# State-space loop of a Mamba block: scan decays in PSUM, feeds per state, B and C in one bank each

**Profiler page.** One profiled execution on the slowest core, in us unless ns is written; L12 is line 12 of the kernel. 1 busy time (PEld: TensorE's weight loads), 2 busy tenths in 40 slices (PEclk: granted clock), 3 DMA queues, 4 the chain that ended last, 5 costly groups with the idle time before them and its releaser, 6 DMA issues. The chain is left out here.

```text
span 939.9 us, 7908 instructions; the slowest of 8 cores (930.7 to 939.9 us)
## 1 busy us (share of the span) xinstructions
PE 587.1 (62%) x2269; PEld 323.0 (34%) x2269; DVE 710.4 (76%) x972; ACT 379.1 (40%) x820; POOL 380.0 (40%) x211
## 2 busy tenths in 40 slices
PE   4000001799847679975767576756576567988977
PEld 2000000546634237742324232422242223465455
DVE  4998995245467956669997999699959994853953
ACT  3300000445418324284407541753166423854863
POOL 0335200124303610037763676367725871940940
PEclk8555555788967779977778777878977778999999
DMA  3980000000000000000000000000000000000000
GB/s 86 275 252 0 0 3 1 0 1 1 2 12 0 1 0 1 0 12 0 0 1 12 0 1 0 12 0 1 0 11 1 0 0 1 1 1 1 1 1 12
DMA packets 14159, 16.53 MB, mean 18 GB/s; under 512 B 7370, under 2 KB 10404, under 8 KB 13604
## 3 DMA queue, kind: packets, MB, share of 16 engines
q1 hardware_dynamic: 13108, 15.86, 6.1%
q10 hardware_dynamic: 1008, 0.17, 0.1%
HBM read 15.68 MB, written 0.26 MB: 17 GB/s over the span
## 5 line engine op out<-in xcount | busy, mean ns | idle before, releaser
L727 POOL TENSOR_TENSOR m_hs<-m_hs,m_cb 128x1024 f32<-128x1024 f32 x67 | 212.9, 3192 | 104.2 <-DVE m_hs L661 104.2
L661 DVE TENSOR_TENSOR_SCAN m_hs<-m_dA,m_inp 128x1024 f32<-128x1024 f32 x72 | 224.2, 3148 | 0.3
L444 PE MATMUL m_bank<-m_hs,w_c_ident 128*128 128x512 f32 x268 | 163.3, 764 | 35.2 <-POOL m_hs L727 35.2
L547 ACT ACTIVATE m_dA<-m_delta,m_decay 128x510 f32<-128x510 f32 x144 | 94.2, 711 | 38.0 <-DVE m_hs L661 33.1
L444 PEld LDWEIGHTS m_bank<-m_hs,w_c_ident 128*128 128x128 f32 x268 | 66.6, 252 | 120.5 <-issue 68.0
L2118 PE MATMUL p_tps<-w_c_ident,p_h 128*32 128x128 f32 x4 | 1.0, 415 | 144.0 <-DVE p_h L2188 144.0
L428 PE MATMUL m_bank<-m_bc,sel 96*128 96x512 bf16 x72 | 28.9, 494 | 95.7 <-DVE m_inp L652 81.6
L652 DVE TENSOR_TENSOR m_inp<-m_bank,m_du 128x1024 f32<-128x1024 f32 x72 | 84.1, 1202 | 0.2
L555 ACT ACTIVATE m_cb<-m_bank 128x1024 f32<-128x1024 f32 x36 | 36.8, 1021 | 89.9 <-POOL m_hs L727 66.8
L2112 ACT ACTIVATE p_ht<-p_tps 32x512 f32<-32x512 f32 x1 | 0.6, 587 | 130.2 <-PE p_tps L2118 130.2
L2118 PEld LDWEIGHTS p_tps<-w_c_ident,p_h 128*32 128x32 f32 x4 | 0.4, 129 | 145.2 <-DVE p_h L2188 145.1
(11 more groups left out here) (387 smaller groups left out, 1430.5 us busy)
## 6 DMA issues: line engine op xcount, KB each, us to landing
w_m_in_w<-in_m_in_w SPq DMA_DIRECT2D x5, 256.0 KB
m_hs<-in_m_tap_rows SPq DMA_DIRECT2D x5, 256.0 KB, 2.7
w_c_pos<-in_c_pos SPq DMA_DIRECT2D x1, 1024.0 KB
w_moe_gate<-in_moe_gate SPq DMA_DIRECT2D x1, 1024.0 KB
w_moe_up<-in_moe_up SPq DMA_DIRECT2D x1, 1024.0 KB
w_moe_down<-in_moe_down SPq DMA_DIRECT2D x1, 1024.0 KB
w_l_qkw<-in_l_qkw SPq DMA_DIRECT2D x2, 512.0 KB, 6.5
w_l_rw<-in_l_rw SPq DMA_DIRECT2D x2, 512.0 KB, 6.9
```

The costliest lines, as they stand in the source:

```text
L444: mm = nc.tensor.matmul(y_ps[:, h, :], C.ident[:], hs[:, c % 2, h, s, :], start=False, stop=c == CS[-1 - h] and s == 1)
L547: a = nc.scalar.activation(by_sequence(dA[:, c % 2, h, s, :])[:, :, 1:], by_sequence(delta[:, h, :])[:, :, 1:], ACT.Exp, scale=decay[:, h, ...
L661: nc.vector.tensor_tensor_scan(hs[:, c % 2, h].rearrange("p s t -> p (s t)"), dA[:, c % 2, h].rearrange("p s t -> p (s t)"), inp[:, h].rea ...
L727: nc.gpsimd.tensor_tensor(hs[:, c % 2, h], hs[:, c % 2, h], cb[:, c % 2], ALU.mult)\
```

**Starting point.**

| what | value |
|---|---|
| time, median of 3 runs | 943.89 us (940.68 to 943.91) |
| profiled execution, slowest core (span) | 939.9 us |
| VectorE busy | 710.4 us (76%) |
| TensorE matmul busy | 587.1 us (62%) |
| ScalarE busy | 379.1 us (40%) |
| GpSimd busy | 380.0 us (40%) |
| L661 scan, VectorE, x72 | 224.2 us, mean 3148 ns |
| L652 feed, VectorE, x72 | 84.1 us, mean 1202 ns |
| L727 states x C, GpSimd, x67 | 212.9 us, mean 3192 ns; idle before it 104.2 us |
| L444 y added up, TensorE, x268 | 163.3 us, mean 764 ns |
| L547 decays, ScalarE, x144 | 94.2 us, mean 711 ns |
| L555 copy of C, ScalarE, x36 | 36.8 us, mean 1021 ns |
| mean granted TensorE clock of the cores | 0.784 to 0.874 |

**Computes.**

```python
delta = softplus(dt @ dtw + dtb)          # 2 sequences x 256 tokens x 256 channels
A = -exp(A_log)                            # channels x states
def step(h, inp):
    d_t, b_t, c_t, u_t = inp
    dA = exp(d_t[..., None] * A)
    h = dA * h + (d_t * u_t)[..., None] * b_t[:, None, :]
    y = einsum('bdn,bn->bd', h, c_t)
    return h, y
y = scan(step) + u * D
y = y * silu(z)
return y @ ow
```

**Patch.** The decays get one buffer for each half in PSUM (banks 2 and 3 for half 0, 6 and 7 for half 1) in place of two for each half in SBUF, so the exponentials of pass c+1 wait for the scan of pass c. A feed now makes one state for both halves instead of both states of one half, into one of two buffers; feeds of the next pass stand between the scans. B has bank 0 and C bank 1, one state at a time (at the first pass B has both, at the last pass C has both), and C is copied one state at a time. The last multiply by C reads PSUM. `du` is made wholly on VectorE, and the zeros at the start of each sequence in `dA` are written by VectorE instead of GpSimd.

```diff
-        dA, hs = (sb(f"{name}_{k}", [P, 2, H, 2, T]) for k in ("dA", "hs"))
-        inp = sb(f"{name}_inp", [P, H, 2, T])
+        hs, inp = (sb(f"{name}_{k}", [P, 2, H, 2, T]) for k in ("hs", "inp"))
...
-        b_ps, c_ps, y_ps, o_ps, rank_ps = banks[:, 0:2, :], banks[:, 2:4, :], banks[:, 4:6, :], banks[:, 6, :], banks[:, 7, :]
+        y_ps, o_ps, rank_ps = banks[:, 4:6, :], banks[:, 0, :], banks[:, 7, :]
+        dA = [banks[:, 2:4, :], banks[:, 6:8, :]]
+
+        def b_ps(c, s):
+            return banks[:, s if c == 0 else 0, :]
+
+        def c_ps(c, s):
+            return banks[:, s if c == CS[-1] else 1, :]
...
-            def make_b(c):
+            def make_b(c, s):
 
                 if c:
-                    pe.wait_ge(fed.sem, fed.at((c - 1, H - 1)))
+                    pe.wait_ge(fed.sem, fed.at((c, 0) if s else (c - 1, 1)))
+                nc.tensor.matmul(b_ps(c, s), sel[:, 2 * c + s, :], bc[:], start=True, stop=True)\
+                    .then_inc(b_made.sem, b_made.step((c, s)))
...
-            make_b(0)
-            make_c(0)
+            make_b(0, 0)
+            make_b(0, 1)
             for h in HS:
                 nc.tensor.matmul(y_ps[:, h, :], skip_w[:, h, :], u[:, h, :], start=True, stop=False)
+            make_c(0, 0)
+            make_b(1, 0)
+            make_c(0, 1)
             for c in CS:
                 if c + 1 in CS:
-                    make_b(c + 1)
-                    make_c(c + 1)
+                    make_b(c + 1, 1)
+                    if c + 1 != CS[-1]:
+                        make_c(c + 1, 0)
                 if c:
-                    add_up(c - 1)
-            add_up(CS[-1])
+                    add_up(c - 1, 1)
+                if c + 2 in CS:
+                    make_b(c + 2, 0)
+                    make_c(c + 1, 1)
+                elif c + 1 in CS:
+                    make_c(c + 1, 0)
+                    make_c(c + 1, 1)
+                add_up(c, 0)
...
             def decays(c, h):
-                if c >= 2:
-                    act.wait_ge(scanned.sem, scanned.at((c - 2, h)))
+                if c:
+                    act.wait_ge(scanned.sem, scanned.at((c - 1, h)))
                 for s in range(2):
-                    a = nc.scalar.activation(by_sequence(dA[:, c % 2, h, s, :])[:, :, 1:], by_sequence(delta[:, h, :])[:, :, 1:],
+                    a = nc.scalar.activation(by_sequence(dA[h][:, s, :])[:, :, 1:], by_sequence(delta[:, h, :])[:, :, 1:],
                                              ACT.Exp, scale=decay[:, h, 2 * c + s:2 * c + s + 1])
...
-            def feed(c, h):
-                dve.wait_ge(b_made.sem, b_made.at(c))
-                if c:
-                    dve.wait_ge(scanned.sem, scanned.at((c - 1, h)))
-                nc.vector.tensor_tensor(inp[:, h], b_ps[:], du[:, h:h + 1, :].to_broadcast([P, 2, T]), ALU.mult)\
-                    .then_inc(fed.sem, fed.step((c, h)))
+            def feed(c, s):
+                dve.wait_ge(b_made.sem, b_made.at((c, s)))
+                if c >= 2:
+                    dve.wait_ge(scanned.sem, scanned.at((c - 2, H - 1)))
+                nc.vector.tensor_tensor(inp[:, c % 2, :, s, :], b_ps(c, s).unsqueeze(1).to_broadcast([P, H, T]), du[:], ALU.mult)\
+                    .then_inc(fed.sem, fed.step((c, s)))
 
             def scan(c, h):
-                dve.wait_ge(fed.sem, fed.at((c, h)))
+                dve.wait_ge(fed.sem, fed.at((c, 1)))
                 dve.wait_ge(decayed.sem, decayed.at((c, h)))
                 if c >= 2:
 
                     dve.wait_ge(y_summed.sem, y_summed.at((c - 2, h)))
-                nc.vector.tensor_tensor_scan(hs[:, c % 2, h].rearrange("p s t -> p (s t)"), dA[:, c % 2, h].rearrange("p s t -> p (s t)"),
-                                             inp[:, h].rearrange("p s t -> p (s t)"), 0.0, ALU.mult, ALU.add)\
+                nc.vector.tensor_tensor_scan(hs[:, c % 2, h].rearrange("p s t -> p (s t)"), dA[h].rearrange("p s t -> p (s t)"),
+                                             inp[:, c % 2, h].rearrange("p s t -> p (s t)"), 0.0, ALU.mult, ALU.add)\
                     .then_inc(scanned.sem, scanned.step((c, h)))
...
+            feed(0, 0)
+            feed(0, 1)
             for c in CS:
-                if c == 0:
-                    for h in HS:
-                        feed(0, h)
-                        scan(0, h)
-                else:
-                    for h in HS:
-                        feed(c, h)
-                    for h in HS:
-                        scan(c, h)
+                for h in HS:
+                    if h or c == 0:
+                        if c + 1 in CS:
+                            feed(c + 1, h)
+                    scan(c, h)
+                    if h and c + 2 in CS:
+                        feed(c + 2, 0)
...
-            nc.vector.tensor_tensor(last, last, cb[:, c % 2], ALU.mult).then_inc(last_weighed.sem, last_weighed.step("step"))
+            nc.vector.tensor_tensor(last, last, banks[:, 0:2, :], ALU.mult).then_inc(last_weighed.sem, last_weighed.step("step"))
```

More of the change, by code:

```diff
@@ L314, in mamba @@
         conv, prod = room(hs[:, 0, 0], BATCH, H, SEQ), room(hs[:, 0, 1], K, SEQ)
-        mag, pos = room(inp[:, 0], BATCH, H, SEQ), room(inp[:, 1], BATCH, H, SEQ)
+        mag, pos = room(inp[:, 1, 0], BATCH, H, SEQ), room(inp[:, 1, 1], BATCH, H, SEQ)
         banks = ps(f"{name}_bank", [P, 8, 512])
         bank = banks[:].rearrange("p (b c) t -> p b c t", b=BATCH)
-        b_ps, c_ps, y_ps, o_ps, rank_ps = banks[:, 0:2, :], banks[:, 2:4, :], banks[:, 4:6, :], banks[:, 6, :], banks[:, 7, :]
+        y_ps, o_ps, rank_ps = banks[:, 4:6, :], banks[:, 0, :], banks[:, 7, :]
[4 more added lines that the diff above has]
+            return banks[:, s if c == CS[-1] else 1, :]
         def cen_ps(b):
@@ L346, in mamba @@
         projected, dt_made = marks("projected", IN), marks("dt_made", halves)
-        b_made, c_made, y_summed, outs = marks("b_made", CS), marks("c_made", CS), marks("y_summed", steps[:-1]), marks("outs", [0])
+        states = [(c, s) for c in CS for s in range(2)]
+        b_made, c_made, y_summed, outs = marks("b_made", states), marks("c_made", states), marks("y_summed", steps[:-1]), \
+            marks("outs", [0])
         rank_done = sem(f"{name}_rank_done")
@@ L354, in mamba @@
         magged = marks("magged", halves)
-        decayed, c_copied = marks("decayed", steps), marks("c_copied", CS)
+        decayed, c_copied = marks("decayed", steps), marks("c_copied", states)
         rates = sem(f"{name}_rates")
@@ L361, in mamba @@
             "lowed", "highed", "rested", "midded", "parted", "summed"))
-        multiplied, multiplied_first = sem(f"{name}_multiplied"), sem(f"{name}_multiplied_first")
+        multiplied, zeroed = marks("multiplied", BS), sem(f"{name}_zeroed")
         positive = marks("positive", halves)
         rated = sem(f"{name}_rated")
-        fed, scanned, gated, last_weighed = marks("fed", steps), marks("scanned", steps), marks("gated", (1, 0)), \
+        fed, scanned, gated, last_weighed = marks("fed", states), marks("scanned", steps), marks("gated", (1, 0)), \
             marks("last_weighed", ("step", "states", "total"))
@@ L421, in _ @@
                         .then_inc(dt_made.sem, dt_made.step((b, h)))
-            def make_b(c):
+            def make_b(c, s):
                 if c:
-                    pe.wait_ge(fed.sem, fed.at((c - 1, H - 1)))
-                for s in range(2):
-                    mm = nc.tensor.matmul(b_ps[:, s, :], sel[:, 2 * c + s, :], bc[:], start=True, stop=True)
-                mm.then_inc(b_made.sem, b_made.step(c))
-            def make_c(c):
-                if c:
[L433 to L436, removed]
@@ L438, in add_up @@
-            def add_up(c):
-                for h in HS:
[L440 to L446, removed]
+                    pe.wait_ge(fed.sem, fed.at((c, 0) if s else (c - 1, 1)))
@@ new lines, in make_b, with make_c @@
+                nc.tensor.matmul(b_ps(c, s), sel[:, 2 * c + s, :], bc[:], start=True, stop=True)\
+                    .then_inc(b_made.sem, b_made.step((c, s)))
+            def make_c(c, s):
+                if c == 0 and s == 0:
+                    pe.wait_ge(fed.sem, fed.at((0, 1)))
+                elif c == CS[-1] and s == 0:
+                    pe.wait_ge(fed.sem, fed.at((c, 1)))
+                elif c < CS[-1]:
+                    pe.wait_ge(c_copied.sem, c_copied.at((c, 0) if s else (c - 1, 1)))
+                else:
+                    pe.wait_ge(c_copied.sem, c_copied.at((c - 1, 1)))
+                nc.tensor.matmul(c_ps(c, s), sel[:, N + 2 * c + s, :], bc[:], start=True, stop=True)\
+                    .then_inc(c_made.sem, c_made.step((c, s)))
@@ L449, in _, with add_up @@
+            def add_up(c, h):
+                pe.wait_ge(weighed.sem, weighed.at((c, h)))
+                for s in range(2):
```

(89 more changed lines are left out.)

**Outcome.** Run time went down by 7.0%.

The changed kernel takes 877.27 us (median of 5 runs, 875.34 to 895.44) against 943.91 us before (940.68 to 945.0): a ratio of 0.930, 95% interval 0.928 to 0.932, a gain of 66.6 us. One run, the 895.44 us, was a disturbed one; here and in the experiments a median is over all runs and a ratio over the undisturbed ones alone, so the two can differ by some tenths of a per cent.

The account below looks back on a forecast made before the run. VectorE was to bound a pass at 6.8 us, counted as 7.1 us with TensorE's delays. Gains of 44 us (passes), 6 (second scans) and 10 (last multiplies), less 7 (starts), made 53 us: 891 us, range 877 to 909.

Parts of the forecast that it names:

- The bound before: State loop before the change: a scan and a GpSimd multiply exclude each other, four operations of 2.2 us filling 8.8 us.
- A scan with its decays in PSUM behaves like the feed: State loop: with decays in PSUM, scans keep their lone 2.26 us beside GpSimd, as feeds keep 1.19 to 1.23 us.
- Single copies of the decays do not bind: State loop: one decay buffer per half suffices, as ScalarE has 3.5 us for each pair of exponentials.
- A pass of 7.1 us: Steady state loop: VectorE alone needs 6.8 us, TensorE holds scans up part of the time, so 7.1 us.
- The 26 passes: Passes after the first two of each of five calls: 1.7 us gained each, 44 us in all.
- The first pass, 1.2 us, and the last multiply, 2 us a call: Five calls: the blocked second scan returns 5 x 1.2 = 6 us, the last multiply 5 x 2 = 10 us.
- The start costs 1.3 us a call: Start of each call: three feeds ahead of the first scan cost an estimated 5 x 1.3 = 7 us.
- The wait that was forecast: Start of each call: one of three feeds ahead of the first scan stands behind the skip matmuls; within the 1.3 us.
- The total: Whole kernel: 53 us gained, 891 us predicted, range 877 to 909 us; chance of faster by over 0.5% 0.93.
- The strongest rival: State loop: PSUM-decay scans still exclude GpSimd or run slower; with single buffers and later start, 955 us; slower had 0.04.

**Why the prediction was right, and where it was short.**

The main cause of the measured gain is that a scan with both inputs in SBUF and a GpSimd multiply could not run at the same time, and that with the decays in PSUM they can. The number that shows it: with every other part of the change kept and the decays alone put back in SBUF, the kernel took 976.4 us, 99 us more than the changed kernel's 877.3 us and 3.3% more than the kernel before (943.9 us).

- **The bound before: two scans and two GpSimd multiplies exclude each other, four operations of 2.2 us in turn, 8.8 us a pass.** Right. With GpSimd's multiply cut to two elements a lane, in the kernel before, all 72 scans took 2.26 to 2.29 us, a pass 6.63 us and the kernel 868.7 us. One such two-element multiply took 0.20 us beside a feed and 2.03 us, up to the scan's end, when issued 0.2 us into a scan. The wait goes the other way too: with the decays put back in SBUF in the changed kernel, a scan that began 1.1 us into a multiply took 3.40 us, 1.25 of them up to the multiply's end. So each waits for the whole of the other. The Trainium skill, SBUF — State Buffer, section Who interferes with whom, says that VectorE and GpSimd share one pair of ports, that a VectorE instruction with two SBUF inputs contends with a GpSimd instruction that reads SBUF, and that of this contention "it's an exclusive lock"; these runs agree, 0.20 against 2.03 us.
- **A scan with its decays in PSUM behaves like the feed.** Right. The changed kernel's scans take 2262 to 2282 ns beside GpSimd multiplies of 2.35 us. With only one half's decays in PSUM, in the old order, that half's scans took 2.26 us and the other half's 2.60 us, and the kernel 883.1 us (0.933 of before). The same section of the Trainium skill says that a VectorE instruction with at most one SBUF input, outside the modes that use both port pairs, does not contend; the 2.26 us beside 2.60 us agree.
- **Single copies of the decays do not bind.** Right: no scan waited for its decays (VectorE idle 0.0 us before its 72 scans), and ScalarE's exponentials waited for the scans (42.9 us of its idle time).
- **A pass of 7.1 us, because TensorE at a low clock would hold the scans up for part of the time.** Wrong, and this is the term that was mis-sized: a pass is 6.84 us, which is two feeds and two scans and a gap of 0.1 us, the 6.8 us that the forecast had for VectorE alone. The granted clock in the loop rose from 0.76 to 0.91, with the same matmuls in a shorter pass, and four matmuls of an addition took 1.98 us. The 0.3 us a pass for TensorE stood on a low clock in the loop that did not come. The 26 passes returned 26 x 1.95 = 51 us and not 44. With half of the additions left out the pass stayed at 6.83 us.
- **The first pass, 1.2 us, and the last multiply, 2 us a call.** Right in size: the second scan of a call fell from 3.49 to 2.28 us and the last multiply from 3.18 to 1.22 us; from last multiply to final addition it was 7.8 us and is 5.5. The reason for the last multiply is the same exclusion: with C still in SBUF and GpSimd's multiply cut to two elements a lane, it took 1.23 us.
- **The start costs 1.3 us a call.** Too low. In one call the time from final addition to the next call's first scan went from 20.7 to 25.7 us (in the last three calls on all cores 20.6 to 22.9 before, 23.6 to 26.2 after). Of the 5.0 us, 2.4 are feeds that only moved ahead of the first scan, so 2.6 are a cost. The wait that was forecast is there, 1.1 us: the third feed waits for its row of B, whose matmul stands behind those of the skip term. Not foreseen was that the projections ahead of the loop meet a clock of 0.85 in place of 0.95; two groups of them, 10 and 8 matmuls, took 3.68 and 2.77 us where they had taken 2.83 and 1.88 us.
- **The unchanged stages.** They were left out of the sum, and they nearly cancel. The block of experts between the calls took 1.8 us less, its granted clock 0.97 in place of 0.94; that it is the clock is argued, no run isolates it. The stage before the calls took 1.0 us more, which is within the spread of its cores (275 to 283 us), and the stages after them 1.2 us more; the cause of these is not shown.
- **The total.** 891 us was forecast and 877.3 us measured, inside the range of 877 to 909 us by only 0.3 us, which was partly luck: 53 us forecast, 66.6 us measured. In the profiled executions the five calls gave back 64.4 us (the last three with 16 states 13.9 each, where 12.1 were forecast, the first 15.4, the one with 8 states 7.3, where 5.3 were). Of the 13.6 us that were missed, the passes are 7, the other parts of the calls 4, and 2 are between the profiled executions, which differ by 64.2 us, and the medians of the runs.
- **The strongest rival, a scan that still excludes GpSimd with its decays in PSUM.** It did not happen. It was priced at 955 us; the nearest case that was run, decays in SBUF in the new order, took 976.4 us, which says that the price was too low.

The new order of feeds and scans brought no gain that can be told apart, and with the decays in SBUF it lost. With the old order and half of the decays in PSUM the kernel reached 0.933 (0.928 to 0.938) of before, with the whole change 0.930 (0.928 to 0.932). The order is there to free the banks: decays for both halves need four, and y needs two, so B and C have one each.

**What to carry to other kernels.**

Where a VectorE operation has two lengths in the trace, one near twice the other, lay its starts beside GpSimd's before anything else. If the lone durations of the two engines' operations add up to the pass, suspect that they exclude each other, and test it by cutting GpSimd's operation to a few elements with every semaphore kept. Here moving one input to PSUM then gave back the whole overlap, and moving it for half of the data gave nearly as much. The kernel around the exclusion decides what it costs (8.79 us a pass in one order, 9.29 us in another), but neither order removed it. And when a pass gets shorter, do not carry TensorE's clock of before into the estimate.

**What the runs showed that was not expected.**

- Less work for TensorE made the kernel slower: with half of the additions left out the granted clock in a loop was 0.53 in place of 0.91, and the time 885.8 us in place of 877.3 us, though the passes were as long. The output projection behind each loop took 3.78 us in place of 1.99.
- A GpSimd multiply of two elements a lane occupied GpSimd for 2.03 us, ten times its own 0.20 us, when it was issued just behind the start of a scan. In a profile such an engine looks busy while it waits.
- A scan reading one input from PSUM takes 2.28 us, the same as one reading both from SBUF alone (2.26 to 2.29 us), and ScalarE's exponentials were slightly shorter into PSUM: a mean of 681 ns in place of 711 ns, and in the kernel with one half's decays in PSUM a median of 674 ns for that half and 707 ns for the other.
